# Attention scores from two fp32r parts instead of three bf16 parts, two heads in the halves of TensorE's rows

### What is the reference?

```python
qkv = jnp.einsum('bsd,ed->bse', x, qkv_w) + qkv_b
q, k, v = ...
scores = jnp.einsum('bhqe,bhke->bhqk', q, k) * scale
attn = jax.nn.softmax(scores, axis=-1)
out = jnp.einsum('bhqk,bhke->bhqe', attn, v)
```

### Which lines change?

q and k are split into two fp32r parts (a high part by ScalarE, a low part by VectorE, straight from PSUM), and three products are summed over 3 x 16 = 48 rows, 50 with the maximum. Each stack now holds two heads on top of each other, at partitions 0 and 64, so each score matmul uses one half of TensorE's rows; the order is such that a score matmul and the maximum matmul behind it use different halves. The scratch tensor is gone: the parts are copied from SBUF to the stacks. The columns of the query and key weights are reordered on the host to suit. The number of stack loads per batch is the same (48), that of maximum rows doubles (four per group). The shared net's first weight loads move from before batch 6 to behind it (not shown in the diff below). The stacks need 4 bytes per number, for half as many columns.

```diff
-PARTS_Q = (0, 0, 0, 1, 1, 2)
-PARTS_K = (0, 1, 2, 0, 1, 0)
+PARTS_Q = (0, 0, 1)
+PARTS_K = (0, 1, 0)
 NS = len(PARTS_Q)
 KS_ROWS = NS * HD
 KM_ROWS = KS_ROWS + 2
+HALF = P // 2
+LOADS = 16 * 2 * 2 * NS
...
             QS, KS = [None] * 2, [None] * 2
             for i in range(2):
-                QS[i] = sb1(f"QS{i}", [P, H, S], BF16)
-                KS[i] = sb1(f"KS{i}", [P, H, S], BF16)
+                QS[i] = sb1(f"QS{i}", [P, H // 2, S], F32R)
+                KS[i] = sb1(f"KS{i}", [P, H // 2, S], F32R)
             VO = [sb1(f"VO{i}", [P, TB, H, 32]) for i in range(2)]
             probs = sb1("probs", [P, 2, GH, S])
-            qk = sb1("qk", [P, 2, S])
-            rest = sb1("rest", [P, 2, S])
-            parts = sb1("parts", [P, 3, 4, S], BF16)
+            parts = [sb1("parts0", [P, 2, 4, S], F32R)]
+            mparts = sb1("mparts", [GH * TB, 2, 2, P], F32R)
+            sb1("gap", [P, S])
             xn, xnT = [sb1("xn0", [P, TB, D])], [sb1("xnT0", [P, KD, S])]
+            with ExitStack() as early:
+                parts.append(early.enter_context(
+                    nc.sbuf_tensor("parts1", [P, 2, 4, S], F32R)))
             xn += [sb1(f"xn{i}", [P, TB, D]) for i in range(1, 3)]
             xnT += [sb1("xnT1", [P, KD, S])]
             xrT = sb1("xrT", [P, KD, S])
...
             ):
                 sp.dma_start(dst, src).then_inc(w_in, 16)
-            def scratch_out(a, par, c):
-                sp.wait_ge(q3_done, 4 * a + c + 1)
-                apart(sp)
-                if c == 0 and not (isinstance(a, int) and a < 2):
-                    for g in range(NG):
-                        sp.wait_ge(stack_in[g], 16 * 2 * NS * (a - 1))
-                apart(sp)
-                sp.dma_start(scratch[par, :, c].rearrange("n p s -> p n s"), parts[:, :, c, :]
-                             ).then_inc(scr_out, 16)
             def stack_load(a, par, g):
                 if g == 0:
-                    sp.wait_ge(scr_out, 64 * (a + 1))
+                    sp.wait_ge(lo_done, 4 * (a + 1))
                     apart(sp)
                     if not (isinstance(a, int) and a < 2):
                         sp.wait_ge(s_ready, 64 * (a - 1))
                     apart(sp)
-                for n in range(NS):
-                    for dst, part, c in ((QS, PARTS_Q[n], 0), (KS, PARTS_K[n], 2)):
-                        src = scratch[par, part, c + g // 2].rearrange("(h d) s -> d h s", d=HD)
-                        sp.dma_start(dst[par][n * HD:(n + 1) * HD, g * GH:(g + 1) * GH, :],
-                                     src[:, g % 2 * GH:(g % 2 + 1) * GH, :]
-                                     ).then_inc(stack_in[g], 16)
+                for r in range(2):
+                    at = (2 * g + r) * HD
+                    for n in range(NS):
+                        to = r * HALF + n * HD
+                        for dst, part, c in ((QS, PARTS_Q[n], 0), (KS, PARTS_K[n], 2)):
+                            sp.dma_start(dst[par][to:to + HD, 2 * g:2 * g + 2, :].bitcast(F32),
+                                         parts_of(a)[at:at + HD, part, c:c + 2, :].bitcast(F32)
+                                         ).then_inc(stack_in[g], 16)
             def max_rows(a, par, g):
                 sp.wait_ge(m2_done, NG * a + g + 1)
                 apart(sp)
                 for n in range(2):
-                    sp.dma_start(QS[par][KS_ROWS + n:KS_ROWS + n + 1, g * GH:(g + 1) * GH, :],
-                                 mparts[:, g % 2, n, :]).then_inc(mrow_in[g % 2], 16)
+                    for r in range(2):
+                        row = r * HALF + KS_ROWS + n
+                        sp.dma_start(QS[par][row:row + 1, 2 * g:2 * g + 2, :].bitcast(F32),
+                                     mparts[r * 2 * TB:(r + 1) * 2 * TB, g % 2, n, :].bitcast(F32)
+                                     ).then_inc(mrow_in[g % 2], 16)
             def context_load(a):
...
                 if nxt:
                     stack_load(b + 1, 1 - par, 0)
                 max_rows(b, par, 1)
+                if nxt:
+                    stack_load(b + 1, 1 - par, 1)
                 if prv2:
                     turned_store(b - 2)
-                if nxt:
-                    stack_load(b + 1, 1 - par, 1)
                 if prv:
                     context_load(b - 1)
+                if nxt:
+                    stack_load(b + 1, 1 - par, 2)
                 max_rows(b, par, 2)
                 if nxt:
-                    stack_load(b + 1, 1 - par, 2)
+                    stack_load(b + 1, 1 - par, 3)
                 max_rows(b, par, 3)
                 if nxt:
-                    stack_load(b + 1, 1 - par, 3)
-                if nxt2:
-                    for c in range(3):
-                        scratch_out(b + 2, par, c)
-                if nxt:
                     max_rows(b + 1, 1 - par, 0)
-                if nxt2:
-                    scratch_out(b + 2, par, 3)
-            sp.wait_ge(tri_set, 1)
+            sp.wait_ge(w_in, 16 * 10)
             for i in range(2):
-                sp.dma_start(KS[i][KS_ROWS:KM_ROWS], tri[:, 1, :]).then_inc(ones_in, 16)
-            for c in range(4):
...
                                    xnT[0][:, k, :],
                                    start=(k == 0), stop=(k == KD - 1))
                 mm.then_inc(qkmm_done, 1)
-                return qk_done, 4 * a + c + 1
+                return lo_done, 4 * a + c + 1
             def project_v(a, i, prev):
                 misc_free(prev)
...
             def max_scores(a, par, m):
                 if m % GH == 0:
-                    pe.wait_ge(stack_in[m // GH], 16 * 2 * NS * (a + 1))
-                for q in range(TB):
-                    n = 4 * m + q
+                    pe.wait_ge(stack_in[m // GH], LOADS * (a + 1))
+                for step in range(TB):
+                    n = 4 * m + step
+                    at, q = rows_of(step + 1), m % 2 * 2 + step // 2
                     if not (isinstance(a, int) and a == 0 and n < 2):
                         pe.wait_ge(max_done, 64 * a + n - 1)
-                    pe.matmul(bank[4 + n % 2][:], QS[par][0:KS_ROWS, m, q * P:(q + 1) * P],
-                              KS[par][0:KS_ROWS, m, :], start=True, stop=True
+                    pe.matmul(bank[4 + n % 2][:],
+                              QS[par][at:at + KS_ROWS, m // 2, q * P:(q + 1) * P],
+                              KS[par][at:at + KS_ROWS, m // 2, :], start=True, stop=True
                               ).then_inc(mx_ready, 1)
                     yield
...
                 g, kb = divmod(s, TB)
                 if kb == 0 and j == 0:
-                    pe.wait_ge(mrow_in[g % 2], 32 * (2 * b + g // 2 + 1))
+                    pe.wait_ge(mrow_in[g % 2], 64 * (2 * b + g // 2 + 1))
                     if isinstance(b, int) and b == 0 and g == 0:
-                        pe.wait_ge(ones_in, 32)
+                        pe.wait_ge(ones_in, 64)
                 n = GH * s + j
                 last = n - NSB if n >= NSB else (n - 1) % NSB - NSB
                 if not (isinstance(b, int) and b == 0 and last < 0):
                     pe.wait_ge(exp_done, 64 * b + last + 1)
-                h = g * GH + j
-                pe.matmul(bank[n % NSB][:], KS[par][0:KM_ROWS, h, kb * P:(kb + 1) * P],
-                          QS[par][0:KM_ROWS, h, :], start=True, stop=True).then_inc(s_ready, 1)
+                at, i = rows_of(j), 2 * g + j // 2
+                pe.matmul(bank[n % NSB][:],
+                          KS[par][at:at + KM_ROWS, i, kb * P:(kb + 1) * P],
+                          QS[par][at:at + KM_ROWS, i, :], start=True, stop=True
+                          ).then_inc(s_ready, 1)
             def values(b, par, s):
...
                     act.wait_ge(vmm_done, 2 * a)
                 act.activation(xnT[0][:, k, :], projected(a, k)[:], ACT.Copy).then_inc(xnT_done, 1)
-            def copy_qk(a, c):
+            def high_part(a, c):
                 act.wait_ge(qkmm_done, 4 * a + c + 1)
-                if not (isinstance(a, int) and a == 0 and c < 2):
-                    act.wait_ge(r1_done, 4 * a + c - 1)
-                act.activation(qk[:, c % 2, :], projected(a, c)[:], ACT.Identity,
-                               bias=bqks[:, c:c + 1]).then_inc(qk_done, 1)
-            def second_part(a, c):
-                act.wait_ge(r1_done, 4 * a + c + 1)
-                if not (isinstance(a, int) and a == 0):
-                    act.wait_ge(scr_out, 64 * a)
-                act.activation(parts[:, 1, c, :], rest[:, c % 2, :], ACT.Copy).then_inc(q2_done, 1)
+                if c == 0 and not (isinstance(a, int) and a < 2):
+                    for g in range(NG):
+                        act.wait_ge(stack_in[g], LOADS * a)
+                    apart(act)
+                act.activation(parts_of(a)[:, 0, c, :], projected(a, c)[:], ACT.Identity,
+                               bias=bqks[:, c:c + 1]).then_inc(hi_done, 1)
```

(111 more changed lines are left out.)

### What did one profiled run look like?

How to read it: one execution, slowest core, us unless ns; L and a number is a source line. 1 busy time by engine, 2 the same in 40 slices (tenths; PEclk the granted TensorE clock), 3 DMA queues, 4 the chain that set the end, 5 groups by cost and what they waited for, 6 DMA issues and landing times.

```text
span 994.4 us, 20451 instructions
## 1 busy us (share of the span) xinstructions
PE 866.7 (87%) x5232; PEld 514.6 (52%) x5233; DVE 680.4 (68%) x1656; ACT 600.7 (60%) x1355; POOL 262.4 (26%) x253
## 2 busy tenths in 40 slices
PE   5639999989999998999999999986249999979996
PEld 2202424435444443443543533445248999979995
DVE  5447778777878877878778788724655555546775
ACT  4205676666676576567667567665136666667772
POOL 4600131220250151142134030030520000025775
PEclk9858999999999999999999999995569999999998
DMA  3691132133233133223325325010233444434554
GB/s 123 138 257 36 56 99 72 38 96 72 52 123 78 45 113 90 52 76 109 79 69 145 92 70 200 3 44 27 106 123 123 127 129 129 132 115 132 174 173 129
DMA packets 91707, 100.49 MB, mean 101 GB/s; under 512 B 14822, under 2 KB 85606, under 8 KB 91366
## 3 DMA queue, kind: packets, MB, share of 16 engines
q1 hardware_dynamic: 85478, 82.70, 29.5%
q0 software_dynamic: 6144, 16.79, 5.5%
HBM read 59.26 MB, written 39.85 MB: 100 GB/s over the span
## 4 chain that ended last, share of the span: by engine, by line
PE 54%; DVE 9%; issue 7%; ACT 4%; DMA 3%; POOL 2%; DVEq 1%; ACTq 0%; POOLq 0%; SPq 0%
PE bank L799 16%; PE bank L546 6%; PE bank L614 6%; PE bank L601 6%; PE bank L521 3%; DVE mneg L1282 3%; PE bank L582 2%; PE bank L810 2%; DMA got<-y_rows,result_now 2%; PE bank L531 2%; PE bank L665 2%; PE bank L837 2%; PE bank L635 2%; PE bank L654 1%; PE bank L623 1%
## 5 line engine op out<-in xcount | busy, mean ns | idle before, releaser
L1282 DVE TENSOR_REDUCE mneg<-bank 128x1 f32<-128x512 f32 x512 | 335.8, 683 | 121.7 <-PE bank L546 120.0
L1027 ACT ACTIVATE probs<-bank 128x512 f32<-128x512 f32 x512 | 284.5, 602 | 222.7 <-PE bank L601 221.5
L546 PE MATMUL bank<-KS,QS 96*128 96x512 bf16 x512 | 203.6, 398 | 21.9 <-DVE mneg L1282 14.8
L601 PE MATMUL bank<-QS,KS 98*128 98x512 bf16 x512 | 196.3, 386 | 18.8 <-DMA QS<-mparts 14.8
L614 PE MATMUL bank<-probs,VO 128*32 128x512 f32 x1024 | 137.8, 610 | 6.3 <-ACT o_sb L973 5.8
L601 PEld LDWEIGHTS bank<-QS,KS 98*128 98x128 bf16 x512 | 50.6, 99 | 155.3 <-ACT probs L1027 74.7
L1933 POOL DMA_INDIRECT got<-y_rows,result_now x64 | 74.4, 1163 | 184.8 <-issue 174.2
L546 PEld LDWEIGHTS bank<-KS,QS 96*128 96x128 bf16 x512 | 50.1, 98 | 114.2 <-DVE mneg L1282 87.3
L1876 POOL DMA_INDIRECT x_rows<-xn,rows_i x64 | 66.7, 1042 | 35.7 <-DVE rows_i L1494 19.1
L1866 POOL TENSOR_TENSOR rstd<-var,minus_half 128x4 f32<-128x4 f32 x16 | 16.4, 1023 | 207.6 <-DVE var L1345 207.6
L799 PE MATMUL bank<-w,xT 128*128 x432 | 71.1, 300 | 0.0
(11 more groups left out here) (138 smaller groups left out, 1252.1 us busy)
## 6 DMA issues: line engine op xcount, KB each, us to landing
qk_parts<-parts SPq DMA_DIRECT2D x32, 384.0 KB, 2.5
QS<-qk_parts SPq DMA_DIRECT2D x192, 64.0 KB, 3.0
KS<-qk_parts SPq DMA_DIRECT2D x192, 64.0 KB, 3.1
xt<-x_rows SPq DMA_DIRECT2D x72, 128.0 KB, 2.0
y_rows<-yt SPq DMA_DIRECT2D x72, 128.0 KB, 1.9
xs<-in_x SPq DMA_DIRECT2D x8, 512.0 KB, 7.6
x_turned<-xrT SPq DMA_DIRECT2D x8, 512.0 KB, 3.1
xs<-x_turned SPq DMA_DIRECT2D x16, 256.0 KB, 4.3
```

The costliest lines, as they stand in the source:

```text
L546: pe.matmul(bank[4 + n % 2][:], QS[par][0:KS_ROWS, m, q * P:(q + 1) * P], KS[par][0:KS_ROWS, m, :], start=True, stop=True).then_inc(mx_rea ...
L601: pe.matmul(bank[n % NSB][:], KS[par][0:KM_ROWS, h, kb * P:(kb + 1) * P], QS[par][0:KM_ROWS, h, :], start=True, stop=True).then_inc(s_read ...
L1027: act.activation(probs[:, s % 2, j, :], bank[(GH * s + j) % NSB][:], ACT.Exp, scale=HD ** -0.5).then_inc(exp_done, 1)
L1282: dve.tensor_reduce(mneg[:, g % 2, m % GH * TB + q:m % GH * TB + q + 1], bank[4 + n % 2][:], AX.X, ALU.max, negate=True).then_inc(max_done, 1)
```

### How long did it take before?

| what | value |
|---|---|
| time, median of three executions | 996.89 us |
| profiled execution: its own time, its span | 996.2 us, 994.4 us |
| busy, whole span: TensorE / weight loads / VectorE / ScalarE / GpSimd | 866.7 / 514.6 / 680.4 / 600.7 / 262.4 us |
| busy, 100 to 200 us of the span, same order | 96.06 / 39.08 / 75.30 / 65.97 / 21.50 us |
| busy, 500 to 600 us of the span, same order | 94.81 / 41.90 / 78.34 / 66.58 / 27.89 us |
| granted TensorE clock, 100 to 200 us and 500 to 600 us (share of full speed) | 1.00 and 1.00 |
| chain that ended last, share of the span | PE 54%, DVE 9%, issue 7%, ACT 4%, DMA 3% |

### What was predicted before the run?

The prediction took TensorE and VectorE to limit each other in turn in the attention stage, about two thirds of the span. Its sum, 997 - 40 - 8, gave about 949 us; it predicted 952 us, range 918 to 996 us.

### Did it help?

Slower: a run takes 5.2% more time than it did.

The changed kernel took 1055.03 us (median; 1042.31 to 1067.99), the kernel before 996.13 us beside it: a ratio of 1.052, 95% interval 1.0448 to 1.0592. It is 5% slower. The profiled execution is the slowest of five at 1067.99 us; the spans of the five follow the mean granted TensorE clock (1066.2 us at 0.871, 1060.2 at 0.878, 1051.7 at 0.887, 1046.2 at 0.890, 1040.5 at 0.900; before 994.4 at 0.943), so its trace shows the same loss, somewhat enlarged.

What follows compares the result with a forecast made beforehand.

Steps and rivals of the forecast that it cites:

- The sum: Whole kernel: 997 us less 40 us in the attention stage and 8 us in the prologue, about 949 us.
- the halves overlap: Attention stage: score and maximum matmuls in different row halves overlap, saving up to 0.88 us per slot, 40 us left.
- some extra gaps at the changes between half and full rows: Attention stage: gaps where matmuls change between half and full rows, already allowed for in the 40 us saving.
- way to the other side: Slower case, chance of slower 0.17: no overlap, 0.1 us gaps totalling 40 us, projection waits; ends near 1025 us.
- the projection waits for the low part: Attention stage, slower case: the projection waits for VectorE's low part; no size of its own given.
- the prologue gains 8 us: Prologue: with two parts loaded straight from SBUF, the first stack load can start about 8 us sooner.
- VectorE takes over: Attention stage: TensorE's savings count until VectorE, busy 78 of 100 us, sets the time; it covers most of 113 us.

### Why was the prediction wrong?

**The step that failed, and the main cause, which the prediction did not have.** The sum took 40 us off the attention stage; in the profiled executions the stage became 69.8 us longer (656.5 instead of 586.7 us). With its score matmuls on half of TensorE's rows the granted clock falls to 1.2 GHz, twice in most batches from the third on, and TensorE then sets the pace at half speed until the clock is back. That half rows do this was shown on the kernel before, with three bf16 products instead of six and nothing else of the change: over 48 and 50 rows the kernel took 1152.99 us (1126.37 to 1162.12) with a clock of 0.82 in the attention stage, over 96 and 98 rows, the added ones zero, 1000.69 us with 0.99 (996 to 997 us and 0.99 before the change). In the profiled execution of the changed kernel (1067.99 us) 38 of 128 slots had a lowered clock and were together 58.7 us longer than before; the other 90 were 11.1 us longer. The prediction does not name the clock: it took its paces from rows at full clock and kept them, though the change alters the very matmuls that fill the stage.

It is not that TensorE had to wait more. Ahead of one fall it was busy 4.80 of 5.70 us; in the same place of the kernel before it was busy 4.81 of 5.70 us, and the clock stayed at 1.00. The second fall of the same batch came behind 10.20 us without any idle time. Whether the fewer rows as such or the changes between half and full rows bring the clock down is not shown.

**Predicted: the halves overlap, and 40 us come of it.** The mechanism was right: a score and a maximum matmul start within 0.01 us of each other, and with the overlap taken away the changed kernel took 1254.94 us. The size was wrong. Of up to 0.88 us a slot hardly anything is left at full clock: a pair follows a pair after 0.34 us, where two full-row matmuls took 0.44 us, and a pair alone between other work takes 0.43 us; and the changes to and from full rows cost more. Two score matmuls, four transposes and four score matmuls take 1.74 us in the changed kernel and 1.84 us with full-row bf16 matmuls.

**Predicted: some extra gaps at the changes between half and full rows, within the 40 us.** They are there, but they were sized too small in the sum. With bf16 matmuls the same stretch takes 2.09 us in half rows and 1.84 us in full rows: 0.09 us more into one group of transposes and 0.15 us more out of it. The prediction's own way to the other side (no overlap, gaps of 0.1 us at some 50 changes a batch, the projection's wait) had their size about right and put them at 40 us, as much as the gain that the sum kept. Its terms add up to 997 + 40 - 8 = 1029 us before the projection's wait, not 1025 us. It was the right direction with the wrong reason: overlap came, and in the slots at full clock the gaps and waits, less what overlap gave, left only those 11.1 us. So the slower kernel does not bear that way out.

**Predicted, on the way to the other side: the projection waits for the low part.** It does: 14.2 us between 100 and 600 us (by the starts of the exponentials, the slot with the second projection is 8.7 us instead of 7.5 us in batches 2 to 5). Over batches 1 to 5 this slot makes 5.9 us of the 11.1 us at full clock.

**Predicted: the prologue gains 8 us.** It gained 3.9 us. The first stack load went out 6.0 us earlier (25.89 instead of 31.85 us), and then the 48 loads followed each other every 0.63 us instead of 0.47 us, which takes part of that back.

**Predicted: VectorE takes over.** It did not; in the stage it was busy 450 us in both kernels, and waited longer for TensorE (120.3 instead of 90.7 us between 100 and 600 us).

What stays open: fp32r parts over full rows were not tried, since stacks without two heads on top of each other need twice the room, so the cost of fp32r alone is known only for half rows. Nor was the changed kernel seen at full clock throughout: with four added full-row matmuls in each of three slots a batch it took 1047.5 us at a clock of 0.94 in the stage.

### What carries over to other kernels?

A matmul with fewer rows of contraction costs the same time (0.22 us from start to start for 512 bf16 columns, with 48 and 50 rows as with 96 and 98), and in the form for half the rows it can cost the engine's clock. Before packing two small matmuls into the halves, compare the granted clock of the stretch in both kernels; where it falls, try full rows with zeros, which kept it up here. Where halves are used, put the half-row matmuls next to each other, since the change to full rows cost 0.09 us and the way back 0.15 us here (no run tried this by itself). When the other engines' busy times stay as they were and the kernel is slower, look at the clock by stretches first.

### What had not been expected of the hardware

- Zero rows keep the clock: with 48 of 96 rows zero the attention stage had 0.99, with 48 rows 0.82, for the same products.
- The same busy time of TensorE, 4.8 of 5.7 us, stood ahead of a fall of the clock with half-row matmuls and was followed by none with full-row ones.
- Doing more did not cost time: 224 added half-row matmuls left the stage at 656.0 us (656.5 us), as the clock rose from 0.88 to 0.93.
- With half-row matmuls one after the other instead of side by side the clock was lower: 0.72 in the stage instead of 0.88, for the same fp32r matmuls.
- DMA issues from SBUF to SBUF were dearer than from DRAM to SBUF at the same 64 KB: one every 0.63 us instead of 0.47 us, though they landed sooner, after 2.4 us instead of 3.0 us (medians).
